# Two cross attentions: the operands placed by transfers, one division per tile, and a new order of a step

## The edit

The selection matrices go. The queue of SyncE copies the high and low parts of queries and keys by transfers to every fourth row of a `qk` tile that holds all four units; the fourth row of each group is for the maxima and a constant one. The score ring has two buffers for two heads each, the transposed scores have one such buffer instead of two, and the projections fill `ps_small`. The outputs of a step are copied out undivided; per tile, transfers gather the denominators, ScalarE makes the reciprocals, transfers spread them, and GpSimd multiplies. Keys are projected two tiles ahead, queries one. The diff, cut; lines removed are mostly those of the functions above:

```diff
+MAX_ROW = 3
+OPERAND_LOADS = 16 * UNITS * PARTS
+def every_fourth_row(tile, first):
+    rows = tile[first:first + 1]
+    (pitch, _), inner = rows.ap[0], [list(x) for x in rows.ap[1:]]
+    return bass.AP(tensor=rows.tensor, offset=rows.offset, ap=[[4 * pitch, P // 4]] + inner)
...
-        qk = [sb(f"qk{v}", [P, 2, E], F32R) for v in two]
+        qk = [sb(f"qk{v}", [P, UNITS, 2, E], F32R) for v in two]
+        raw = [sb(f"raw{v}", [P, UNITS, E]) for v in two]
+        rec_rows = sb("rec_rows", [P, UNITS, E])
-        on = [sb(f"on{v}", [P, 2, E]) for v in two]
+        on = sb("on", [P, UNITS, E])
-        ps_scores = [ps(f"ps_scores{v}", [P, 512]) for v in two]
-        ps_sT = [ps(f"ps_sT{v}", [P, 2, 2 * E]) for v in two]
+        ps_scores = [ps(f"ps_scores{v}", [P, 2, 512]) for v in two]
+        ps_sT = ps("ps_sT", [P, 2, 512])
...
+            def move_operands(c, at, which):
+                pair, v = c.body * 2 + at, at % 2
+                waits_apart(sp, core.passed, (lo_ready, 2 * pair + (2 if which == 0 else 1)))
+                if not (is_first(c) and at < 2):
+                    waits_apart(sp, core.passed, (sT_filled, 8 * pair - 8))
+                for u in range(UNITS):
+                    for part, source in enumerate((hi, lo, hi) if which == 0 else (hi, hi, lo)):
+                        sp.dma_start(every_fourth_row(qk[v][:, u, which, :].bitcast(F32), part),
+                                     source[v][ROW * u:ROW * u + ROW, which, :].bitcast(F32))\
+                          .then_inc(ops_loaded[v], 16)
...
+            def gather_denominators(c, at):
+                pair, v = c.body * 2 + at, at % 2
+                waits_apart(sp, core.passed, (out_freed, c.number(OUT, "O", 4 * at + 3) + 2))
+                waits_apart(sp, core.passed, (ln_ready, pair))
+                for u in range(UNITS):
+                    sp.dma_start(den[ROW * u:ROW * u + ROW, :], every_fourth_row(raw[v][:, u, :], 1))\
+                      .then_inc(den_loaded, 16)
+            def spread_reciprocals(c, at):
+                pair = c.body * 2 + at
+                waits_apart(sp, core.passed, (rec_ready, pair + 1))
+                waits_apart(sp, core.passed, (on_ready, pair))
+                for u in range(UNITS):
+                    sp.dma_start(every_fourth_row(rec_rows[:, u, :], 0), rec[ROW * u:ROW * u + ROW, :])\
+                      .then_inc(rec_loaded, 16)
+            def body(c):
+                for at in two:
+                    if not (is_last(c) and at == 1):
+                        move_operands(c, at + 1, 1)
...
+                    if not (is_first(c) and at == 0):
+                        gather_denominators(c, at - 1)
+                    if not (is_last(c) and at == 1):
+                        move_operands(c, at + 1, 0)
+                    if not (is_first(c) and at == 0):
+                        spread_reciprocals(c, at - 1)
...
             def queries_and_maxima(c, j):
-                pe.wait_ge(scores_freed, c.number(SCORES, "S", j, 3) + 1)
+                pe.wait_ge(scores_freed, c.number(SCORES, "S", j, 1) + 1)
-                pe.matmul(ps_small[:, 0:E], sel[:, u, 0, :], hi[v][:, 0, :], start=True, stop=False)
+                pe.matmul(ps_small[:, 0:E], ident_r[:, :], qk[v][:, u, 0, :], start=True, stop=False,
+                          skip_group_check=True)
...
             def scores(c, j, duo):
+                if u == 0 and duo == 0:
+                    pe.wait_ge(ops_loaded[v], 2 * OPERAND_LOADS * (c.body + at // 2 + 1))
...
+            def scores_T_bands(c, j, duo):
+                wait(pe, exp_ready, 2 * c.step(j) + duo)
+                if second:
+                    for m in two:
+                        add_band(ps_sT[:, m, :])
...
             def output(c, at):
+                pe.wait_ge(on_ready, c.body * 2 + at + 1)
...
             def body(c):
+                    queries_and_maxima(c, j)
                     if more:
+                        scores_bands(c, j + 1, 0)
+                    scores_T_bands(c, j, 0)
+                    if more:
+                        scores(c, j + 1, 0)
+                    scores_T(c, j, 0)
+                    if more:
+                        scores_bands(c, j + 1, 1)
+                        scores(c, j + 1, 1)
                     if not (is_first(c) and j == 0):
                         values(c, j - 1)
+                    if u == 3 and not is_last(c):
+                        project(c, "Pk", at + 2)
+                    if u == 0 and not (is_last(c) and at == 1):
+                        project(c, "Pq", at + 1)
+                    if u == 1 and not (is_last(c) and at == 1):
+                        project_v(c, at + 1)
+                    scores_T_bands(c, j, 1)
+                    scores_T(c, j, 1)
+                    if u == 3 and not (is_first(c) and at == 0):
+                        output(c, at - 1)
+                    if second and u == 1 and not is_first(c):
+                        gate_output(c, at - 2)
...
             def body(c):
+                    keep_queries(c, j)
+                    exps(c, j, 0)
                     if u == 1 and not (is_last(c) and at == 1):
+                        keep_v(c, at + 1)
+                    if u == 1 and not (is_first(c) and at == 0):
+                        reciprocals(c, at - 1)
+                    exps(c, j, 1)
...
+            def divide(c, at):
+                pool.wait_ge(rec_loaded, 64 * pair + 64)
...
+                pool.tensor_tensor(on[:, :, :], raw[v][:, :, :], rec_rows[:, :, :], ALU.mult).then_inc(on_ready, 1)
...
+                dve.tensor_reduce(rows[:, :, 2 * duo:2 * duo + 2, MAX_ROW],
+                                  ps_scores[duo][:, :, 0:2 * KW].rearrange("p m (h k) -> p h m k", h=2),
                                   AX.X, ALU.max, negate=True).then_inc(scores_freed, 1)
...
+            def keep_outputs(c, j):
+                dve.wait_ge(out_filled, c.number(OUT, "O", j) + 1)
...
+                dve.tensor_copy(raw[at % 2][:, u, :], ps_out[:, 0:E]).then_inc(out_freed, 1)
...
                 for j in range(BODY):
+                    if more:
+                        maxima(c, j + 1, 0)
+                    if not (is_first(c) and j == 0):
+                        keep_outputs(c, j - 1)
                     if u == 3 and not is_last(c):
+                        projected(c, "Pk", at + 2)
+                    if u == 0 and not (is_last(c) and at == 1):
+                        projected(c, "Pq", at + 1)
+                    if more:
+                        maxima(c, j + 1, 1)
+                    if u == 2 and not is_last(c):
+                        normalise(c, at + 2)
...
```

More of the change, by code:

```diff
@@ L614, with project_step @@
 BODY = 2 * UNITS
-def project_at(second):
-    return 1 if second else 0
+def project_step(kind):
+    return {"Pk": 3, "Pq": 0, "V": 1}[kind]
 def xattn_orders(second):
-    scores, small, out = [("Pq", 0), ("Pk", 0)] + [("S", 0, i) for i in range(4)], [("V", 0), ("QK", 0)], []
+    small, scores, out = [("Pk", 0), ("Pq", 0), ("V", 0), ("Pk", 1)], [("S", 0, 0), ("S", 0, 1)], []
     for g in range(STEPS):
[L626 to L629, removed]
+        p, u = divmod(g, UNITS)
+        small += [("QM", g)]
+        if u == 3 and p + 2 < PAIRS:
+            small += [("Pk", p + 2)]
+        if u == 0 and p + 1 < PAIRS:
+            small += [("Pq", p + 1)]
+        if u == 1 and p + 1 < PAIRS:
             small += [("V", p + 1)]
[L631 to L634, removed]
         if g + 1 < STEPS:
-            small += [("QK", g + 1)]
-            scores += [("S", g + 1, i) for i in range(4)]
-        small += [("QM", g)]
+            scores += [("S", g + 1, 0), ("S", g + 1, 1)]
         if g >= 1:
             out += [("O", g - 1)]
-    out += [("O", STEPS - 1), ("Y", PAIRS - 1)] + [("Z", PAIRS - 1)] * second
+        if u == 3 and p >= 1:
+            out += [("Y", p - 1)]
+        if second and u == 1 and p >= 2:
+            out += [("Z", p - 2)]
+    out += [("O", STEPS - 1)]
+    if second:
+        out += [("Z", PAIRS - 2)]
+    out += [("Y", PAIRS - 1)] + [("Z", PAIRS - 1)] * second
     return [{item: n for n, item in enumerate(order)} for order in (scores, small, out)]
@@ new lines, in spread_reciprocals @@
+            def spread_reciprocals(c, at):
[9 more added lines that the diff above has]
+                        move_operands(c, at + 1, 1)
+                    if not second and not is_last(c):
+                        waits_apart(sp, core.passed, (small_freed, c.number(SMALL, "V", at) + 1))
+                        next_context(c, at + 2)
+                    if not (is_first(c) and at == 0):
[4 more added lines that the diff above has]
+                        spread_reciprocals(c, at - 1)
+                    if second and not (is_first(c) and at == 0) and not (is_last(c) and at == 1):
+                        waits_apart(sp, core.passed, (gated_ready, c.body * 2 + at))
```

(180 more changed lines are left out.)

158 lines of the change are left out of this document (50 added, 108 removed).

## The computation

```python
def _L0_xattn_ref(x, c, Wq, bq, Wk, bk, Wv, bv, Wo, bo):   # stage "b"; x, c: (64, 64, 256)
    q, k, v = _proj(Wq, bq, x), _proj(Wk, bk, c), _proj(Wv, bv, c)
    ...                                  # to (b, h, t, kc), kc = 8; rotary on half of kc
    q = _rope(q, d_rope)
    k = _rope(k, d_rope)
    scores = jnp.einsum('bhqd,bhkd->bhqk', q, k) / jnp.sqrt(jnp.float32(kc))
    p_attn = jax.nn.softmax(scores, axis=-1)
    out = jnp.einsum('bhqk,bhkd->bhqd', p_attn, v)
    out = out.transpose(0, 1, 3, 2).reshape(b, ch, t_t)
    return _proj(Wo, bo, out)

def _L1_xattn_ref(mask, encodings, w_in, b_in, w_out, b_out, w_ct, b_ct, local_size):   # stage "e"
    ...                                  # q, k, v all from x
    scores = jnp.einsum('bqhd,bkhd->bhqk', q, k) / jnp.sqrt(jnp.asarray(d, q.dtype))
    band = jnp.abs(idx[:, None] - idx[None, :]) <= local_size        # 64
    attn = jax.nn.softmax(jnp.where(band[None, None], scores, neg), axis=-1)
    o = jnp.einsum('bhqk,bkhd->bqhd', attn, v).reshape(n, t, e)
    o = jnp.transpose(o @ w_out.T + b_out, (0, 2, 1))
    y = jax.nn.relu(o) * encodings
    return jnp.einsum('nit,io->not', y, w_ct) + b_ct[None, :, None]
```

## Where the time went without the edit

| what | before |
|---|---|
| time, median of 3 runs | 4678.58 us |
| the profiled execution, its span | 4674.2 us, 4672.1 us |
| TensorE busy | 4007.8 us (86%) |
| VectorE busy | 2293.5 us (49%) |
| ScalarE busy | 2020.3 us (43%) |
| GpSimd busy | 874.3 us (19%) |
| VectorE reduction of 128x512 (b), of 128x384 (e) | 687 ns, 554 ns |
| ScalarE exponential of 128x1024 (b), of 128x768 (e) | 1021 ns, 812 ns |

### Its profile

The page is one execution under the profiler, slowest core; times in us unless marked ns, Lnnn a source line. Parts: engine busy times, 40 slices in busy tenths (PEclk is TensorE's granted clock), DMA queues, the critical chain, the costliest instruction groups (busy, mean ns, idle before and its releaser), DMA issues. The chain is left out here.

```text
span 4672.1 us, 80334 instructions
## 1 busy us (share of the span) xinstructions
PE 4007.8 (86%) x27413; PEld 2778.2 (59%) x27414; DVE 2293.5 (49%) x4683; ACT 2020.3 (43%) x4150; POOL 874.3 (19%) x1173
## 2 busy tenths in 40 slices
PE   5887788888879296999999999999699999998765
PEld 3655455555559264566666666666566666667765
DVE  7886466666643744434444444344254455543312
ACT  3443455555541010555555555555255555553111
POOL 1222111111100043322222222222011111110023
PEclk8787688788879555999999999999699999999877
DMA  1000000000000133200000000000000000001034
GB/s 46 0 0 9 14 6 4 4 4 6 4 18 29 56 97 100 74 0 0 0 0 0 0 0 0 0 0 1 16 6 4 6 4 4 4 6 63 29 118 135
DMA packets 84738, 101.55 MB, mean 22 GB/s; under 512 B 12066, under 2 KB 73134, under 8 KB 84640
## 3 DMA queue, kind: packets, MB, share of 16 engines
q1 hardware_dynamic: 75920, 80.44, 5.6%
q0 software_dynamic: 8720, 19.81, 1.6%
HBM read 69.14 MB, written 27.00 MB: 21 GB/s over the span
## 5 line engine op out<-in xcount | busy, mean ns | idle before, releaser
L1916 PE MATMUL d_ps_chunk<-d_w_qkv,d_xT 128*128 128x512 f32 x1536 | 714.2, 599 | 0.6 <-ACT d_xT L1999 0.6
L2118 DVE TENSOR_REDUCE d_ss<-d_sq 128x4 f32<-128x512 f32 x256 | 175.3, 685 | 766.6 <-ACT d_sq L2020 766.6
L1916 PEld LDWEIGHTS d_ps_chunk<-d_w_qkv,d_xT 128*128 128x128 f32 x1536 | 275.9, 191 | 258.1 <-issue 251.4
L1110 DVE TENSOR_REDUCE e_mx<-e_ps_scores 128x2 fp32r<-128x384 f32 x512 | 262.0, 554 | 295.7 <-PE e_ps_scores L865 295.6
L1110 DVE TENSOR_REDUCE b_mx<-b_ps_scores 128x2 fp32r<-128x512 f32 x512 | 330.1, 687 | 114.7 <-PE b_ps_scores L865 114.6
L2016 ACT ACTIVATE d_raw<-d_ps_chunk 128x512 f32<-128x512 f32 x256 | 152.9, 597 | 426.3 <-PE d_ps_chunk L1916 425.8
L1956 PEld LDWEIGHTS d_ps_heads<-d_pn,d_vv 64*128 64x128 f32 x2048 | 244.8, 194 | 98.5 <-issue 73.3
L1956 PE MATMUL d_ps_heads<-d_pn,d_vv 64*128 64x64 f32 x2048 | 262.3, 282 | 5.5 <-DVE d_pn L2139 4.2
L2082 POOL TENSOR_TENSOR d_rr<-d_ms,d_power 128x4 f32<-128x4 f32 x256 | 258.1, 1008 | 21.3
L981 ACT ACTIVATE b_pT<-b_ps_sT 128x1024 f32<-128x1024 f32 x256 | 248.0, 1021 | 4.6 <-PE b_ps_sT L881 4.0
L981 ACT ACTIVATE e_pT<-e_ps_sT 128x768 f32<-128x768 f32 x256 | 207.8, 812 | 88.5 <-PE e_ps_sT L881 72.1
(11 more groups left out here) (314 smaller groups left out, 8140.1 us busy)
## 6 DMA issues: line engine op xcount, KB each, us to landing
e_w_gu<-in_moe_w_gu SPq DMA_DIRECT2D x32, 352.0 KB
moe_rows<-s_rows SPq DMA_DIRECT2D x64, 128.0 KB, 2.0
d_w_qkv<-in_L1a_w_qkv SPq DMA_DIRECT2D x12, 512.0 KB, 9.4
e_w_gu<-in_moe_w_gu SPq DMA_DIRECT2D x8, 768.0 KB
e_w_down<-in_moe_w_down SPq DMA_DIRECT2D x32, 176.0 KB
x_rows<-in_x SPq DMA_DIRECT2D x8, 512.0 KB, 7.3
b_ctx<-in_ctx SPq DMA_DIRECT2D x32, 128.0 KB, 2.0
moe_x<-x_rows SPq DMA_DIRECT2D x1, 4096.0 KB, 13.6
```

What stands on the lines that cost most here:

```text
L1110: dve.tensor_reduce(mx[j % 2][:, :, ROW * n + 3 * X_D], ps_scores[n % 2][:, 0:2 * KW].rearrange("p (h k) -> p h k", h=2), AX.X, ALU.max, n ...
L1916: mm = pe.matmul(ps_chunk[c % 2][:, :], xT[q.parity][:, k, :], w_qkv[:, k, c * CHUNK:(c + 1) * CHUNK], start=(k == 0), stop=(k == 1))
L2118: dve.tensor_reduce(ss[c % 2][:, :], sq[c % 2][:, :, :], AX.X, ALU.add).then_inc(ss_ready, 1)
```

## Measured

Run time went up by 4.1%.

| | before | after |
|---|---|---|
| time, median | 4678.58 us (4671.59 to 4692.64) | 4873.17 us (4868.36 to 4874.32) |
| ratio, 95% interval | 1 | 1.0408 (1.0368 to 1.0448) |
| span of the profiled execution | 4672.1 us | 4872.4 us |
| first to last copy of the queries in PSUM by ScalarE, stage b | 497.1 to 1360.1 us: 863 us | 495.1 to 1391.0 us: 896 us |
| the same, stage e | 3365.9 to 4239.7 us: 874 us | 3412.4 to 4429.3 us: 1017 us |

What follows compares the result with a forecast made beforehand. It took chains of waits, more than full engines, to bound both cross-attention stages. Gains of 32 times 1 and 32 times 3.4, about 140 us, less some 10 us for a longer last tile, gave 4545 us, range 4420 to 4680.

Steps and rivals of the forecast that it cites:

- The step that failed: SyncE's queue: 33 transfers a tile at 0.48 us, 16 us, should hide inside a tile of 23 to 25 us.
- The step times: Loop from query product to second reduction: estimated 4.7 us a step in b and 5.0 us in e at full clock.
- a tile's extras: Projections, output and residual added to a tile's steps: about 8 us in b and 4 in e, falling to 5 and 3.
- The gain hoped for from the lighter steps: Stages b and e at full clock: about 3 us a tile gained in b, about 4.5 in e.
- the sum of 140 us: Gain over both stages after the clock's loss: 32 times 1 in b and 32 times 3.4 in e.
- The clock: TensorE, with less to do, loses two thirds of b's gain and a quarter of e's to a lower granted clock.
- The other side: Stages b and e: half clock and late transfers, 2 us more a tile, 4810 us; chance of slower 0.17.
- The longer last tile: Last tile becomes longer, taking some 10 us off the gain of about 140 us.

## Looking back

### Why the prediction was wrong

**The main cause.** A tile is two batch entries, worked off in four steps; its 33 transfers go out one after the other on SyncE's queue and hold it for about 21 us (806.26 to 827.46 in one tile of b). They start late: in b GpSimd finishes the keys' low part only at the tile's start, and in e the load of the next encodings stands ahead of the keys and waits until GpSimd has multiplied with the old ones (its gate), so that the keys go out 2.65 us into the tile shown. The gather of the denominators stands behind the 12 keys and the next queries behind that. So ScalarE waits for the denominators in the second step and TensorE for ScalarE (107.6 us in b, 104.0 in e), and the queries land some 21 us after the tile's start, where the fourth step would want them after some 16 to 17 (an estimate: two steps of 5.8 and 4.3 us in b, 5.8 and 5.3 in e, a third of about 5, and the query product). In b a tile is therefore 21 us plus one step, about 28 us. In e the queries are there when the fourth step, already late, asks for them; there the stall, 3.6 us a time, and the two steps behind it, mostly at half clock, make the tile 32 us. Before, the tiles took 27.2 and 27.5 us. With the 12 transfers of keys left out from the third tile on, and with them the waits for them, the kernel took 4525.52 us, 0.9694 of before (0.9668 to 0.9719), instead of 1.0408.

**The step that failed** is the sentence that the transfers take 16 us of the queue and so hide inside a tile of 23 to 25 us, with two or three microseconds to spare for the next queries. Two things were wrong in it. The price was 0.48 us a transfer, read from loads of constants from device memory; the row copies within the on-chip memory take 0.62 in the trace after (12 in 7.48 us), and the 33 some 21 us instead of 16. And a sum that is below the tile's time does not hide by itself: the queue is a chain with an earliest start and two deadlines. In the same tile of b the gather, possible from 808.25 on, was issued at 814.70, and ScalarE got the denominators at 818.39, 13.4 us after the tile's start; it runs its program in order, so the second exponential, and TensorE behind it, stood still for 4.6 us. The prediction counted the transfers and did not lay them out against the steps that wait for them.

**Removing that one wait does not mend it.** With the reciprocals made from the denominators of the tile before, so that ScalarE does not wait for this tile's gather, the kernel took 4821.67 us. Stage b took the same 896 us, because TensorE's wait for the queries rose from 10.1 to 112.3 us in that stage; stage e took 969 instead of 1017. With the gathers put ahead of the keys the kernel took 4961.98 us, because the queries then came later still.

**The step times were nearly right.** The prediction gave 4.7 us in b and 5.0 us in e for a step at the full clock without a tile's extras, and tiles of 23 to 25 us. The second steps of the tiles, which nothing stops but which have the projection of the values in them, take 4.30 to 5.67 us in b and 5.32 in nearly every tile of e. With the key transfers left out the stages took 803 and 767 us from the first to the last copy of the queries, against 863 and 874 before; that is 25.3 and 24.2 us a tile (the stretch is 127 steps). The gain hoped for from the lighter steps is there when the queue does not hold them up. (By its own terms the gain at the full clock is 3.5 us a tile in b and 4.3 in e, not 3 and 4.5; the sum of 140 us stays the same.)

**The clock was half right.** The prediction expected TensorE, with less to do, to be granted the lower of its two levels more often, and to lose two thirds of b's gain and a quarter of e's. The clock fell from 0.80 to 0.70 in b and from 0.98 to 0.75 in e. In e this was mainly a follower of the stall: the clock is full up to it and mostly half behind it, and with 14 useless matmuls a tile in the idle stretch it was 0.91 and the kernel took 4777.3 us, 96 less. In b it is 0.71 even without the key transfers, yet that stage is then faster than before; so the lower clock does not explain the loss there, and what it costs no run shows. "The default state is throttled, and activity releases the throttle", says the Trainium skill (TensorE: Matmul & The Clock Gate, "Part 1: The HAM clock gate"); the run with the extra matmuls agrees, with 0.75 against 0.91 in e.

**The other side was named, but mispriced.** The prediction's way to a slower kernel was idle TensorE at half clock with late transfers, 4810 us. It was that pair, with the transfers first, and 63 us worse; it was held for the unlikely case because the transfers were thought to have room. The longer last tile, priced at some 10 us, can only lie in the 24 us outside the two stretches; it was not measured by itself.

### What to carry to other kernels

When work moves from compute engines to transfers, draw the queue as one more engine in order: for each transfer the earliest start, the issue time of that very kind of transfer, the landing, and the step that wants it, and for the queue itself what it waits for (here 215.0 us in b for the keys' low part and 323.4 us in e for the gate). Bytes and total queue time can both look harmless (here 15% of the DMA engines and three quarters of a tile) while the transfer that is wanted first stands behind twelve that are not. Here they did not all fit between their source and their deadline, and moving the gathers ahead of the keys only moved the wait. A wait put in the middle of an engine's program stops everything behind it, and here the matmul engine then lost again at half clock.

### What the runs showed of the hardware

A transfer of 32 rows of 1 KB within the on-chip memory held SyncE's queue for 0.59 us and the next came after 0.62, more than the 0.43 and 0.48 of a 64 KB load from device memory, though it moves half the bytes; from issue to landing both took about 1.9 us (medians 1.8 to 2.1). The Trainium skill (DMA: Bandwidth & Descriptors, "Issuing engines are not separate DMA queues") calls the time to initiate a transfer usually small relative to the transfer itself; here it is a third of the 1.9 us, and 33 of them hold the queue for 21 us of a tile of 28, so the measurement decides.

After a stretch of 4.9 us in which TensorE was all but idle, the granted clock was half for most of the next two steps although TensorE was then 84% busy (10.86 of 12.90 us). In e, after 3.7 us without work, it was 0.58 over 5.9 us in which TensorE was busy throughout. The price of a stall is not over when the stall is.
